# Expert stage: gate and up weights as the stationary operand, rows scaled by the norm when loaded

## The chip, the cores and the metric

The kernel runs on one core of a Trainium2 chip. The core has TensorE (PE; its weight loads are listed as PEld), VectorE (DVE), ScalarE (ACT), GpSimd (POOL) and the queue of SyncE (SP), which only issues transfers. The engines run side by side and wait for each other through semaphores. The metric is the device time of one execution in microseconds (us).

## What is computed

An audio tower: 16 signals of 4000 samples are cut into tokens of 16 samples, 16 x 250 = 4000 tokens of width D = 256. A two-layer embedding, a quantized attention and a second attention with 16 heads run first. The change lies behind them, in the mixture of 8 experts, of which each token takes 2:

```python
hn = _rmsnorm(h, ln2_w)
flat = hn.reshape(b * s, d)
probs = jax.nn.softmax(flat @ Wr, axis=-1)
topv, topi = jax.lax.top_k(probs, K)
w = ...                                   # K = 2 weights, normed to 1
g = jnp.einsum('td,edf->etf', flat, Wg)   # E = 8, F = 512
u = jnp.einsum('td,edf->etf', flat, Wu)
...                                       # silu(g) * u, times Wd, summed with w, plus the residual
```

## The kernel before

Up to about 690 us a hand-written pipeline over the 16 signals does everything up to the router. For each token it leaves two rows in `x_rows` (DRAM), sorted by expert: 256 values of h before the norm, then 12 words of metadata (8 expert weights, the token's number, RS and RA, which are the norm's factor for that row and the same times AS = 1/16). The expert weights are in SBUF, each split in two f16 parts (WH, WL, WDH, WDL) and scaled by WS = 256.

The expert stage runs over TILES = 70 tiles of 128 rows of one expert each. The expert's number of a tile lies in `tile_e`; an engine that needs it reads it into a register (`expert`, `value_load`). Each engine has its own program in a fixed order, with a loop over four tiles. For tile i:

- SP (`m_load`) loads the rows into `xin` (2 buffers, semaphores m_x0, m_x1), then the 12 words into `meta` (4 buffers, m_meta0 to m_meta3). The second load first waits until the scatter of tile i-4, the last user of that buffer, has landed (m_sc0 for even tiles, m_sc1 for odd ones).
- PE transposes the rows in f32 (L861) into PSUM bank 2; DVE (L1683, L1685) splits them into xTh and xTl.
- PE multiplies: stationary are 128x128 blocks of the transposed rows, 512 columns of WH or WL stream. Six matmuls fill bank 0 (gate), six bank 1 (up) (L873).
- ACT takes SiLU of the gate with the factor RS (L1132) into `gs`; DVE multiplies by up and RA (L1691) into `ga`, 128 rows by 512.
- PE transposes `ga` in four pieces (L880) into banks 3 and 5; ACT copies them to f16 (L1137), DVE subtracts for the low part (L1698).
- PE runs 12 down matmuls of 256 columns (L888) into bank 4. ACT copies that out, times the expert's weight (L1147, `m_out`), into `yo`.
- POOL (L1731, then L1854) adds the 128 rows to `h2_rows` in DRAM by an indirect DMA, the scatter.

PE's order per tile is: down of tile i-2, gate of tile i, transposes of `ga` of tile i-1, transposes of x of tile i+1, up of tile i. After the last scatter, the sums are loaded, clipped, added and stored.

Of the kernel before, what the change touches and what calls it, by code (L numbers as in the profile page):

```python
# [93 lines left out]
def build(nc, x, tWh, tbh, tWo, tbo, tWr, tbr, aWq, abq, aWk, abk, aWv, abv, ln1, ln2, fWq, fWk, fWv, fWo,  # L94
# [9 lines left out]
    with ctx:  # L104
# [164 lines left out]
        xTh, xTl = ([c4((DC, 128), f16) for _ in range(2)] for _ in range(2))  # L269
        gs = c4((F,))  # L270
        ga = [c4((F,)) for _ in range(2)]
# [41 lines left out]
        b_lg_ps b_lmx b_lexp b_both b_cnt_ps b_dest b_scat b_h2_free  # L313
        m_dve m_counts m_maps m_zero m_fill m_x0 m_x1 m_xT_ps0 m_xT_ps1 m_xT_high m_xT m_g_ps m_u_ps m_silu m_a m_aT_ps m_aT_high
        m_aT m_y_ps m_y m_meta0 m_meta1 m_meta2 m_meta3 m_gate m_sc0 m_sc1
# [63 lines left out]
        def flat(a):  # L379
            return a.rearrange("p a b -> p (a b)")  # L380
# [7 lines left out]
        def _(sp):  # L388
            nkv = NKV * HD
            row = lambda v: v.rearrange("(o n) -> o n", o=1)  # L390

            for free, n in ((s["tok_h0"], 1), (s["tok_h1"], 1), (s["b_h2_st"], 16), (s["b_h2_free"], 1), (s["m_y"], 1),
                            (s["m_xT_ps0"], 1), (s["m_xT_ps1"], 1)):
                sp.sem_inc(free, n)
# [126 lines left out]
        def _(pe):  # L521
# [333 lines left out]

            G, U, XT, AT, Y = 0, 1, 2, (3, 5), 4

            def m_transpose_x(par, use):
                pe.wait_ge((s["m_x0"], s["m_x1"])[par], use * 16)
                for c in range(DC):  # L860
                    last = tr(bank(XT, (DC, 128))[:, c], xin[par][:, 128 * c:128 * (c + 1)], ident)  # L861
                last.then_inc((s["m_xT_ps0"], s["m_xT_ps1"])[par], 1)

            def m_up(i, par, e, which):
                if which == 0:
                    pe.wait_ge(s["m_xT"], i + 1)
                    pe.wait_ge(s["m_silu"], i)
                else:
                    pe.wait_ge(s["m_a"], i)

                for c in range(DC):
                    for n, (xp, wp) in enumerate(((xTh[par], WH), (xTh[par], WL), (xTl[par], WH))):
                        last = mm(bank((G, U)[which], (F,)), xp[:, c], flat(wp[:, ds(e, 1), c, F * which:F * (which + 1)]),  # L873
                                  start=(c == 0 and n == 0), stop=(c == DC - 1 and n == 2))
                last.then_inc((s["m_g_ps"], s["m_u_ps"])[which], 1)

            def m_transpose_a(i, par):
                pe.wait_ge(s["m_a"], i + 1)
                for c in range(FC):
                    last = tr(bank(AT[c // 2], (2, 128))[:, c % 2], ga[par][:, 128 * c:128 * (c + 1)], ident)  # L880
                last.then_inc(s["m_aT_ps"], 1)

            def m_down(i, e):
                pe.wait_ge(s["m_aT"], i + 1)
                pe.wait_ge(s["m_y"], i + 1)
                for c in range(FC):
                    for n, (ap, wp) in enumerate(((gaTh, WDH), (gaTh, WDL), (gaTl, WDH))):
                        last = mm(bank(Y, (D,)), ap[:, c], flat(wp[:, ds(e, 1), c, :]),  # L888
                                  start=(c == 0 and n == 0), stop=(c == FC - 1 and n == 2))
                last.then_inc(s["m_y_ps"], 1)  # L890
# [3 lines left out]

            def m_first_half(i, par, use, e):

                m_up(i, par, e, 0)
                if later(i):
                    m_transpose_a(i - 1, 1 - par)
                if use is not None:  # L900
                    pe.wait_ge(s["m_xT"], i + 1)
                    m_transpose_x(1 - par, use)
                m_up(i, par, e, 1)
# [3 lines left out]
            pe.wait_ge(s["m_maps"], 1)  # L907
            m_transpose_x(0, 1)
            m_first_half(0, 0, 1, expert(0))
            m_first_half(1, 1, 2, expert(1))  # L910

            def m_four_steps(j, last=False):


                e = {0: expert(4 * j), 2: expert(4 * j + 2)}
                for k in range(1, 5):
                    m_down(4 * j + (k - 1), e[k - 1])
                    m_first_half(4 * j + (k + 1), (k + 1) % 2, None if last and k == 4 else 2 * j + (k + 4) // 2, e[k + 1])
                    for n in {1: (1, 3), 2: (4,), 3: (5,), 4: ()}[k]:
                        e[n] = expert(4 * j + n)  # L920

            with pe.Fori(0, (TILES - 2) // 4 - 1) as j:
                m_four_steps(j)
            m_four_steps((TILES - 2) // 4 - 1, last=True)
            m_down(TILES - 2, expert(TILES - 2))
            m_transpose_a(TILES - 1, 1)
            m_down(TILES - 1, expert(TILES - 1))


        @block.scalar  # L930
        def _(act):
# [223 lines left out]
            act.wait_ge(s["m_maps"], 1)  # L1155
            m_silu(0, 0, 0)
# [9 lines left out]
            with act.Fori(1, (TILES - 2) // 4) as j:  # L1166
                m_four_steps(j)
            m_copy_a(TILES - 2)
            m_silu(TILES - 1, 1, TILES // 4)
            m_out(TILES - 2, 0, TILES // 4)  # L1170
            m_copy_a(TILES - 1)
            m_out(TILES - 1, 1, TILES // 4)

# [9 lines left out]
        def _(dve):  # L1183
# [4 lines left out]
            V.memset(mhalf[:], -0.5)  # L1188
            V.memset(asc[:], AS)
            V.memset(epsc[:, 0], EPS)  # L1190
# [488 lines left out]

            def m_copy_x(par, use, i):  # L1680
                dve.wait_ge((s["m_xT_ps0"], s["m_xT_ps1"])[par], use + 1)
# [5 lines left out]
            def m_gate(i, k, round_):  # L1687
                dve.wait_ge(s[f"m_meta{k}"], round_ * 16 + 16)
                dve.wait_ge(s["m_silu"], i + 1)
                dve.wait_ge(s["m_u_ps"], i + 1)  # L1690
                V.scalar_tensor_tensor(ga[k % 2], bank(1, (F,)), meta[k][:, RA - D:RA - D + 1], gs, ALU.mult,  # L1691
                                       ALU.mult).then_inc(s["m_a"], 1)

            def m_copy_a(i):
                for n in range(2):
                    dve.wait_ge(s["m_aT_high"], i * 2 + (n + 1))
                    half = slice(2 * n, 2 * n + 2)
                    last = V.tensor_tensor(gaTl[:, half], bank((3, 5)[n], (2, 128)), gaTh[:, half], ALU.subtract)  # L1698
                last.then_inc(s["m_aT"], 1)

            m_copy_x(0, 1, 0)
            m_copy_x(1, 1, 1)
            m_gate(0, 0, 0)
            with dve.Fori(0, (TILES - 2) // 4) as j:
                for k in range(1, 5):
                    i = 4 * j + k
                    m_copy_a(i - 1)
                    m_copy_x((k + 1) % 2, 2 * j + (k + 1) // 2 + 1, i + 1)
                    m_gate(i, k % 4, j + k // 4)
            m_copy_a(TILES - 2)  # L1710
            m_gate(TILES - 1, 1, TILES // 4)
            m_copy_a(TILES - 1)


# [176 lines left out]
```

## Time and profile before

| | |
|---|---|
| median of 3 runs | 1056.74 us (1056.74 to 1059.41) |
| the profiled execution, own time | 1061.98 us |
| its span | 1060.2 us |
| mean granted TensorE clock | 0.943 |
| PE / DVE / ACT / POOL busy | 906.2 / 702.9 / 526.7 / 326.7 us |

The rows below come from one profiled execution; its span is the time from its first instruction to its last. Times in the rows count from the span's start. Register operations, waits and branches run on an engine's sequencer (marked with a q behind the engine) and count as no busy time. PE's records of a matmul are longer than the distance from one matmul to the next, since matmuls are pipelined.

### The profile page before, as it was taken

To read this page: it belongs to the slowest core of one execution; us is meant where nothing else is said; L and a number is where in the kernel's file an instruction comes from. 1 tells how busy PE (TensorE), PEld (TensorE's weight loads), DVE (VectorE), ACT (ScalarE), POOL (GpSimd) and SP (SyncE) were. 2 spreads that over 40 slices of the span, in tenths; PEclk is the share of its full clock that TensorE was granted. 3 is DMA by queue.
4 is the path that set the end of the run, shared out by engine and by line. 5 is a ranking of instruction groups with operands and counts; after the bars stand their busy time and mean duration, and the time that the engine had idled before them with its cause. 6 is when DMAs were issued, how large, how long until landed. Compare 5 with 4: busy or idle time off the path is not lost.

```text
span 1060.2 us, 22719 instructions
## 1 busy us (share of the span) xinstructions
PE 906.2 (85%) x6358; PEld 592.9 (56%) x6359; DVE 702.9 (66%) x1922; ACT 526.7 (50%) x1150; POOL 326.7 (31%) x515
## 2 busy tenths in 40 slices
PE   2499984699999999999999977279999999999950
PEld 1277772556666666666656643246666666666630
DVE  4977754579999999999899864534444444444425
ACT  1477732466666666666667744223333333333320
POOL 0000001213444444444444332313333333333330
PEclk9999996699999999999999997579999999999985
DMA  5222200000111111110111113423333333333339
GB/s 140 80 64 76 79 21 0 1 2 12 31 31 31 31 31 31 30 26 27 29 31 29 28 40 103 139 58 58 61 61 52 60 61 61 55 56 61 61 50 290
DMA packets 68732, 57.96 MB, mean 55 GB/s; under 512 B 25960, under 2 KB 60426, under 8 KB 68699
## 3 DMA queue, kind: packets, MB, share of 16 engines
q1 hardware_dynamic: 45619, 35.07, 12.4%
q0 software_dynamic: 18272, 17.83, 10.1%
q10 hardware_dynamic: 4808, 4.65, 1.3%
q8 instruction: 17, 0.28, 0.1%
q14 instruction: 16, 0.13, 0.0%
HBM read 29.76 MB, written 27.18 MB: 54 GB/s over the span
## 4 chain that ended last, share of the span: by engine, by line
PE 70%; DVE 12%; DMA 6%; issue 4%; ACT 4%; SPq 2%; POOL 1%; DVEq 0%; ACTq 0%; POOLq 0%
PE bank L873 17%; PE bank L888 9%; PE bank L602 4%; PE bank L564 4%; PE bank L710 4%; PE bank L748 3%; PE bank L735 3%; PE bank L732 3%; PE bank L675 3%; PE bank L880 3%; PE bank L706 3%; PE bank L773 2%; DVE pool L1262 2%; PE bank L628 2%; PE bank L791 2%
## 5 line engine op out<-in xcount | busy, mean ns | idle before, releaser
L873 PE MATMUL bank<-WH,pool 128*128 x560 | 190.6, 381 | 1.5 <-DVE pool L1685 1.1
L1698 DVE TENSOR_TENSOR pool<-bank,pool 128x256 f16<-128x256 f32 x140 | 52.9, 420 | 167.3 <-ACT pool L1137 167.3
L1473 DVE TENSOR_REDUCE pool<-bank 125x4 f32<-125x500 f32 x192 | 125.2, 674 | 15.1 <-PE bank L710 9.1
L1854 POOL DMA_INDIRECT h_rows<-pool x70 | 108.9, 1555 | 24.2 <-issue 24.2
L1046 ACT ACTIVATE pool<-bank 125x500 f32<-125x500 f32 x192 | 106.9, 613 | 10.4 <-PE bank L735 9.8
L888 PE MATMUL bank<-pool 128*128 x840 | 105.2, 274 | 2.0 <-DVE pool L1698 1.4
L873 PE MATMUL bank<-WL,pool 128*128 x280 | 106.7, 381 | 0.0
L564 PE MATMUL bank<-pool 128*128 128x256 f16 x768 | 91.6, 277 | 9.0 <-DVE pool L1262 9.0
L888 PEld LDWEIGHTS bank<-pool 128*128 128x128 f16 x840 | 75.8, 97 | 36.3 <-issue 26.1
L1147 ACT ACTIVATE pool<-bank,pool 128x256 f32<-128x256 f32 x70 | 33.2, 474 | 125.6 <-PE bank L888 125.6
L1731 POOL TENSOR_TENSOR gate_p<-mhalf 1x1 f32<-1x1 f32 x134 | 26.4, 197 | 220.1 <-DMA h_rows<-pool 129.5
L1736 POOL TENSOR_TENSOR pool<-pool,mhalf 125x2 f32<-125x2 f32 x32 | 27.7, 865 | 211.4 <-DVE pool L1356 211.4
L564 PEld LDWEIGHTS bank<-pool 128*128 128x128 f16 x768 | 75.1, 99 | 25.5 <-issue 9.2
L1814 POOL DMA_INDIRECT x_rows<-pool x64 | 79.9, 1249 | 20.4 <-issue 20.4
L1137 ACT ACTIVATE pool<-bank 128x256 f16<-128x256 f32 x140 | 46.1, 381 | 78.1 <-PE bank L880 78.1
L873 PEld LDWEIGHTS bank<-WH,pool 128*128 128x128 f16 x560 | 55.1, 98 | 53.2 <-issue 3.5
L710 PE MATMUL bank<-pool 128*128 128x250 f16 x384 | 74.4, 275 | 4.8 <-DVE pool L1473 2.8
L735 PE MATMUL bank<-pool 128*128 128x500 f16 x192 | 73.6, 397 | 0.4 <-ACT pool L1046 0.2
L983 ACT ACTIVATE pool<-bank,bqk 128x250 f16<-128x250 f32 x64 | 26.6, 466 | 70.0 <-PE bank L602 70.0
L710 PEld LDWEIGHTS bank<-pool 128*128 128x128 f16 x384 | 36.5, 99 | 41.3 <-ACT pool L1037 14.5
L732 PE MATMUL bank<-maskkb,identb 125*128 125x500 bf16 x128 | 50.6, 395 | 8.5 <-DMA pool<-pool 5.9
L1691 DVE SCALAR_TENSOR_TENSOR pool<-bank,pool 128x512 f32<-128x512 f32 x70 | 51.9, 742 | 1.1 <-ACT pool L1132 0.9
(260 smaller groups left out, 1995.5 us busy)
## 6 DMA issues: line engine op xcount, KB each, us to landing
pool<-x_rows SPq DMA_DIRECT2D x70, 128.0 KB, 2.3
pool<-in_L_ffn_Wg SPq DMA_DIRECT2D x16, 256.0 KB, 2.6
pool<-in_L_ffn_Wu SPq DMA_DIRECT2D x16, 256.0 KB, 2.9
pool<-in_L_ffn_Wd SPq DMA_DIRECT2D x8, 512.0 KB, 3.4
h_rows<-pool SPq DMA_DIRECT2D x16, 250.0 KB
pool<-h_rows SPq DMA_DIRECT2D x8, 448.0 KB
out<-pool ACTq DMA_DIRECT2D x8, 448.0 KB
pool<-x_rows SPq DMA_DIRECT2D x70, 6.0 KB, 1.6
```

The lines of the kernel that those rows point to most:

```text
L564: mm(o, hp[par][:, at:at + FULL], wp[:, m, :], start=(m == 0 and n == 0), stop=False)
L710: last = mm(o[:, j], QTs[:, (2 * two + j) * QT + t], KTs[:, g * QT + k:(g + 2) * QT:QT, 0:T], start=(t != k), stop=True, skip_group_check= ...
L732: mm(o, identb[0:T, :], maskkb[0:T, :].unsqueeze(1).to_broadcast([T, REP, T]), start=True, stop=False)
L735: mm(o, KTs[:, ORDER.index(g) * QT + k], QTs[:, pair * QT + t:(pair + REP) * QT:QT, 0:T], start=(t != k), stop=True).then_inc(s["b_st_ps"], 1)
L873: last = mm(bank((G, U)[which], (F,)), xp[:, c], flat(wp[:, ds(e, 1), c, F * which:F * (which + 1)]), start=(c == 0 and n == 0), stop=(c = ...
L888: last = mm(bank(Y, (D,)), ap[:, c], flat(wp[:, ds(e, 1), c, :]), start=(c == 0 and n == 0), stop=(c == FC - 1 and n == 2))
L1046: A(PT[n // NKV % 2][0:T, n % NKV], bank(RING[n % 2], (REP * T,), parts=T), ACT.Exp, scale=float(HD) ** -0.5).then_inc(s["b_exp"], 1)
L1473: V.tensor_reduce(heads_, bank(RING[n % 2], (2, 2, T), parts=T), AX.X, ALU.max).then_inc(s["b_s_max"], 1)
L1691: V.scalar_tensor_tensor(ga[k % 2], bank(1, (F,)), meta[k][:, RA - D:RA - D + 1], gs, ALU.mult, ALU.mult).then_inc(s["m_a"], 1)
L1698: last = V.tensor_tensor(gaTl[:, half], bank((3, 5)[n], (2, 128)), gaTh[:, half], ALU.subtract)
L1814: P.indirect_dma_start(out=x_rows, out_offset=bass.IndirectOffsetOnAxis(ap=dnow[0:T, k, t:t + 1], axis=0), in_=h2[0:T, t], in_offset=None) ...
L1854: P.indirect_dma_start(out=h2_rows, out_offset=bass.IndirectOffsetOnAxis(ap=meta[k].bitcast(i32)[:, NE:NE + 1], axis=0), in_=yo[par], in_o ...
```

## The change

Gate and up are computed transposed. A 128x128 block of the weights is now stationary and the 128 transposed rows of the tile stream, so that a group of 6 matmuls gives 128 of the 512 features for all 128 rows: 4 groups for gate and 4 for up, 48 matmuls of 128 columns where there were 12 of 512. The activated rows come out transposed, as the down matmuls need them, and the four transposes of `ga` are gone. A factor per row can't be applied to the transposed result by a per-partition scale. So ACT scales the loaded rows first: a new `m_scale_x` reads `xin` and `meta` and writes `xs`, which PE transposes (asc now holds WS, so RA is the norm's factor times 256). Gate, up and `gs` have two buffers each. The x load now waits for the scaling (m_xs) and not for the transposes. PE's order per tile becomes: gate of i, transposes of x of i+1, up of i, down of i-1.

```diff
@@ (the names of the semaphores, the buffers xs and gs, the value in asc: left out)
             def m_load(i, k, use):
 
                 r = sp.value_load(tile_in[0:1, ds(i, 1)], min_val=0, max_val=PADROW)
-                sp.wait_ge((s["m_xT_ps0"], s["m_xT_ps1"])[k % 2], use + 1)
+                if later(i, 1):
+                    sp.wait_ge(s["m_xs"], i - 1)
                 sp.dma_start(xin[k % 2], x_rows[ds(r, 128), 0:D]).then_inc((s["m_x0"], s["m_x1"])[k % 2], 16)
                 if not isinstance(i, int) or i >= 4:
                     sp.wait_ge((s["m_sc0"], s["m_sc1"])[k % 2], use * 16 - 16)
...
             def m_up(i, par, e, which):
                 if which == 0:
                     pe.wait_ge(s["m_xT"], i + 1)
-                    pe.wait_ge(s["m_silu"], i)
-                else:
-                    pe.wait_ge(s["m_a"], i)
-
-                for c in range(DC):
-                    for n, (xp, wp) in enumerate(((xTh[par], WH), (xTh[par], WL), (xTl[par], WH))):
-                        last = mm(bank((G, U)[which], (F,)), xp[:, c], flat(wp[:, ds(e, 1), c, F * which:F * (which + 1)]),
-                                  start=(c == 0 and n == 0), stop=(c == DC - 1 and n == 2))
+                if later(i, 1):
+                    pe.wait_ge((s["m_silu"], s["m_a"])[which], i - 1)
+                to = bank((G, U)[which][par], (FC, 128))
+                for f in range(FC):
+                    at = slice(F * which + 128 * f, F * which + 128 * (f + 1))
+                    for c in range(DC):
+                        for n, (wp, xp) in enumerate(((WH, xTh[par]), (WH, xTl[par]), (WL, xTh[par]))):
+                            last = mm(to[:, f], flat(wp[:, ds(e, 1), c, at]), xp[:, c],
+                                      start=(c == 0 and n == 0), stop=(c == DC - 1 and n == 2))
                 last.then_inc((s["m_g_ps"], s["m_u_ps"])[which], 1)
...
-            def m_transpose_a(i, par):
-                pe.wait_ge(s["m_a"], i + 1)
-                for c in range(FC):
-                    last = tr(bank(AT[c // 2], (2, 128))[:, c % 2], ga[par][:, 128 * c:128 * (c + 1)], ident)
-                last.then_inc(s["m_aT_ps"], 1)
...
             def m_four_steps(j, last=False):
...
-                e = {0: expert(4 * j), 2: expert(4 * j + 2)}
+                e = {1: expert(4 * j + 1)}
                 for k in range(1, 5):
-                    m_down(4 * j + (k - 1), e[k - 1])
-                    m_first_half(4 * j + (k + 1), (k + 1) % 2, None if last and k == 4 else 2 * j + (k + 4) // 2, e[k + 1])
-                    for n in {1: (1, 3), 2: (4,), 3: (5,), 4: ()}[k]:
-                        e[n] = expert(4 * j + n)
+                    e[k + 1] = expert(4 * j + k + 1)
+                    m_first_half(4 * j + k + 1, (k + 1) % 2, e[k + 1], more=not (last and k == 4))
+                    m_down(4 * j + k, e[k])
...
-            def m_silu(i, k, round_):
+            def m_scale_x(i, k, round_):
+                act.wait_ge((s["m_x0"], s["m_x1"])[k % 2], 32 * round_ + 16 * (k // 2) + 16)
                 act.wait_ge(s[f"m_meta{k}"], round_ * 16 + 16)
+                if later(i, 1):
+                    act.wait_ge(s["m_xT_ps"], i - 1)
+                A(xs[k % 2], xin[k % 2], ACT.Copy, scale=meta[k][:, RA - D:RA - D + 1]).then_inc(s["m_xs"], 1)
+
+            def m_silu(i, k):
                 act.wait_ge(s["m_g_ps"], i + 1)
-                act.wait_ge(s["m_a"], i)
-                A(gs, bank(0, (F,)), ACT.Silu, scale=meta[k][:, RS - D:RS - D + 1]).then_inc(s["m_silu"], 1)
-
-            def m_copy_a(i):
-                act.wait_ge(s["m_aT_ps"], i + 1)
-                for n in range(2):
-                    A(gaTh[:, 2 * n:2 * n + 2], bank((3, 5)[n], (2, 128)), ACT.Copy).then_inc(s["m_aT_high"], 1)
+                if later(i, 1):
+                    act.wait_ge(s["m_a"], i - 1)
+                A(gs[k % 2], bank((0, 3)[k % 2], (F,)), ACT.Silu, scale=1.0 / WS).then_inc(s["m_silu"], 1)
+
+            def m_copy_a(i, k):
+                act.wait_ge(s["m_a"], i + 1)
+                if later(i):
+                    act.wait_ge(s["m_y_ps"], i)
+                A(flat(gaTh), ga[k % 2], ACT.Copy).then_inc(s["m_aT_high"], 1)
...
-            def m_four_steps(j):
+            def m_four_steps(j, last=False):
                 for k in range(4):
                     i = 4 * j + k
-                    m_copy_a(i)
-                    m_silu(i + 1, (k + 1) % 4, j + (k + 1) // 4)
+                    m_copy_a(i, k)
+                    m_silu(i + 1, k + 1)
+                    if not (last and k == 3):
+                        m_scale_x(i + 3, (k + 3) % 4, j + (k + 3) // 4)
                     m_out(i, k, j)
```

Two places show what stands in the engines' programs. The first is PE's loop over four tiles, at the head of a gate group; ISA and REGISTER_ALU are register operations that compute the address of the next weight block (the profile calls them FUSED_REGOPS and ALU_OP). Before, the whole gate group:

```order
L873 ISA [waits m_silu,m_xT]
L873 MATMUL bank<-WH,pool 128x512
L873 REGISTER_ALU
L873 MATMUL bank<-WL,pool 128x512
L873 MATMUL bank<-WH,pool 128x512
L873 ISA
L873 MATMUL bank<-WH,pool 128x512
L873 REGISTER_ALU
L873 MATMUL bank<-WL,pool 128x512
L873 MATMUL bank<-WH,pool 128x512
```

And in the changed kernel the first half of a gate group, 12 of its 24 matmuls:

```order
L877 ISA [waits m_silu,m_xT]
L877 MATMUL bank<-pool,WH 128x128 x2
L877 REGISTER_ALU
L877 MATMUL bank<-pool,WL 128x128
L877 ISA
L877 MATMUL bank<-pool,WH 128x128 x2
L877 REGISTER_ALU
L877 MATMUL bank<-pool,WL 128x128
L877 ISA
L877 MATMUL bank<-pool,WH 128x128 x2
L877 REGISTER_ALU
L877 MATMUL bank<-pool,WL 128x128
```

The same six products per feature block now have two register operations for each three matmuls of 128 columns, where they had two for each three of 512.

The second place is ACT's program for a tile i outside the loop, before:

```order
L1137 ACTIVATE pool<-bank 128x256 [waits m_aT_ps]
L1137 ACTIVATE pool<-bank 128x256
L1132 ACTIVATE pool<-bank,pool 128x512 [waits m_a,m_g_ps,m_meta1]
L1142 TENSOR_LOAD tile_e
L1142 ISA x2
L1147 ISA [waits m_sc0,m_meta0,m_y_ps]
L1147 ACTIVATE pool<-bank,pool 128x256
```

And in the changed kernel (L1126 is the new scaling, L1148 the output copy, L1143 the reading of the expert's number for it):

```order
L1138 ACTIVATE pool<-pool 128x512 [waits m_y_ps,m_a]
L1132 ACTIVATE pool<-bank 128x512 [waits m_a,m_g_ps]
L1126 ACTIVATE pool<-pool 128x256 [waits m_xT_ps,m_meta3,m_x1]
L1143 TENSOR_LOAD tile_e
L1143 ISA x2
L1148 ISA [waits m_sc0,m_meta0,m_y_ps]
L1148 ACTIVATE pool<-bank,pool 128x256
```

The SiLU no longer waits for metadata. The scaling of tile i+3, which waits for the metadata of that tile, stands between the SiLU of tile i+1 and the output copy of tile i.

## Rows read from the trace of the kernel before

**Rows 1.** The page, part 1: busy time, share of the span, instructions.

```profile
PE 906.2 (85%) x6358; PEld 592.9 (56%) x6359; DVE 702.9 (66%) x1922; ACT 526.7 (50%) x1150; POOL 326.7 (31%) x515
```

**Rows 2.** Line L1147 in 705 to 1030: count, ns min/median/max, first and last start.

```profile
L1147 ACT ACTIVATE pool<-bank,pool x70: 474/474/477, 706.9 to 1024.0; 128x256 f32<-128x256 f32 x70
```

**Rows 3.** The chain that ended last, in order of time: start, duration, what.

```profile
723.80 1.56 PE bank L888 x12
725.36 1.29 PE bank L873 x6
726.66 0.44 PE bank L880 x4
727.10 0.22 PE bank L861 x2
727.31 1.29 PE bank L873 x6
728.61 1.34 PE bank L888 x12
```

**Rows 4.** Stretches: length, busy per engine (PE, PEld, DVE, ACT, POOL), clock, DMA.

```profile
640.00:660.00 20.00, 15.46 (x65) 6.13 (x65) 7.88 (x29) 10.52 (x22) 5.16 (x11) 0.66 0.33 100
850.00:900.00 50.00, 50.00 (x328) 31.93 (x327) 23.59 (x55) 18.82 (x44) 19.09 (x22) 1.00 0.36 57
```

**Rows 5.** Timeline of PE around 317: start, duration, line, tiles, count.

```profile
317.17 0.60 PE L690 MATMUL bank<-identh,pool 125*128 125x125 f16 x8
317.61 0.38 PE L732 MATMUL bank<-maskkb,identb 125*128 125x500 bf16 x1
```

**Rows 6.** PE's sequencer: L888 in 724.00:724.66, L873 in 724.98:725.36, L893 in 726.5:728.1.

```profile
L888 PEldq FUSED_REGOPS  x6: 46/46/46, 724.0 to 724.6; - x6
...
L873 PEldq FUSED_REGOPS  x2: 46/46/46, 725.0 to 725.2; - x2
L873 PEldq ALU_OP  x2: 32/32/32, 725.1 to 725.3; - x2
...
L893 PEldq TENSOR_LOAD <-tile_e x2: 296/297/298, 726.7 to 727.4; - x2
```

**Rows 7.** Groups by line: count, busy us, mean ns, idle before.

```profile
L1132 ACT ACTIVATE pool<-bank,pool 128x512 f32<-128x512 f32 x70 | 48.4, 692 | 0.0
...
L1063 ACT ACTIVATE pool<-pool 125x256 f32<-125x256 f32 x32 | 13.0, 412 | 7.9 <-DVE pool L1539 7.9
...
L873 PEld LDWEIGHTS bank<-WH,pool 128*128 128x128 f16 x560 | 55.1, 98 | 53.2 <-issue 3.5
```

**Rows 8.** Timelines of ACT, POOL and SP for two tiles: start, duration, line.

```profile
804.01 0.47 ACT L1147 ACTIVATE pool<-bank,pool 128x256 f32<-128x256 f32 x1 [1.73 <-PE bank L888]
...
808.85 0.47 ACT L1147 ACTIVATE pool<-bank,pool 128x256 f32<-128x256 f32 x1 [1.99 <-PE bank L888]
...
804.98 1.55 POOL L1854 DMA_INDIRECT h_rows<-pool  x1 [0.23 <-issue]
...
810.24 1.57 POOL L1854 DMA_INDIRECT h_rows<-pool  x1 [0.46 <-issue]
...
809.00 0.33 SPq L501 DMA_DIRECT2D pool<-x_rows  x1
...
814.27 0.33 SPq L501 DMA_DIRECT2D pool<-x_rows  x1
```

**Rows 9.** Scatters (L1854) and metadata loads (L501) in 705 to 1030, issue to landing.

```profile
L1854 POOL DMA_INDIRECT h_rows<-pool x70: 1552/1553/1640, 708.2 to 1027.0; - x70
...
DMA to landing us min/median/max: 3.7/3.9/4.5
...
L501 SPq DMA_DIRECT2D pool<-x_rows x66: 332/333/337, 712.3 to 1012.1; - x66
...
DMA to landing us min/median/max: 1.5/1.6/2.8
```

**Rows 10.** ACT's sequencer, L1142 in 801.0 to 802.2: expert number for an output copy.

```profile
L1142 ACTq FUSED_REGOPS  x2: 37/94/152, 801.2 to 801.6; - x2
...
L1142 ACTq SEQ_ASSERT  x1: 18/18/18, 801.8 to 801.8; - x1
```

More of the change, by code:

```diff
@@ L269, in build @@
         xTh, xTl = ([c4((DC, 128), f16) for _ in range(2)] for _ in range(2))
-        gs = c4((F,))
+        xs = [c4((D,)) for _ in range(2)]
+        gs = [c4((F,)) for _ in range(2)]
         ga = [c4((F,)) for _ in range(2)]
@@ L390, in _ @@
             row = lambda v: v.rearrange("(o n) -> o n", o=1)
-            for free, n in ((s["tok_h0"], 1), (s["tok_h1"], 1), (s["b_h2_st"], 16), (s["b_h2_free"], 1), (s["m_y"], 1),
-                            (s["m_xT_ps0"], 1), (s["m_xT_ps1"], 1)):
+            for free, n in ((s["tok_h0"], 1), (s["tok_h1"], 1), (s["b_h2_st"], 16), (s["b_h2_free"], 1), (s["m_y"], 1)):
                 sp.sem_inc(free, n)
@@ L885, in m_down @@
                 pe.wait_ge(s["m_y"], i + 1)
-                for c in range(FC):
+                for f in range(FC):
                     for n, (ap, wp) in enumerate(((gaTh, WDH), (gaTh, WDL), (gaTl, WDH))):
-                        last = mm(bank(Y, (D,)), ap[:, c], flat(wp[:, ds(e, 1), c, :]),
-                                  start=(c == 0 and n == 0), stop=(c == FC - 1 and n == 2))
+                        last = mm(bank(Y, (D,)), ap[:, f], flat(wp[:, ds(e, 1), f, :]),
+                                  start=(f == 0 and n == 0), stop=(f == FC - 1 and n == 2))
                 last.then_inc(s["m_y_ps"], 1)
@@ L893, in expert, with m_first_half @@
                 return pe.value_load(tile_e[0:1, ds(i, 1)], min_val=0, max_val=NE - 1)
-            def m_first_half(i, par, use, e):
+            def m_first_half(i, par, e, more=True):
                 m_up(i, par, e, 0)
[L898 to L902, printed above, removed]
+                if more:
+                    m_transpose_x(i + 1, 1 - par)
                 m_up(i, par, e, 1)
@@ L1155, in _ @@
             act.wait_ge(s["m_maps"], 1)
-            m_silu(0, 0, 0)
-            def m_four_steps(j):
+            m_scale_x(0, 0, 0)
+            m_scale_x(1, 1, 0)
+            m_silu(0, 0)
+            m_scale_x(2, 2, 0)
+            def m_four_steps(j, last=False):
                 for k in range(4):
                     i = 4 * j + k
-                    m_copy_a(i)
-                    m_silu(i + 1, (k + 1) % 4, j + (k + 1) // 4)
+                    m_copy_a(i, k)
+                    m_silu(i + 1, k + 1)
+                    if not (last and k == 3):
+                        m_scale_x(i + 3, (k + 3) % 4, j + (k + 3) // 4)
                     m_out(i, k, j)
             m_four_steps(0)
-            with act.Fori(1, (TILES - 2) // 4) as j:
+            with act.Fori(1, TILES // 4 - 1) as j:
                 m_four_steps(j)
-            m_copy_a(TILES - 2)
-            m_silu(TILES - 1, 1, TILES // 4)
+            m_four_steps(TILES // 4 - 1, last=True)
+            m_copy_a(TILES - 2, 0)
+            m_silu(TILES - 1, 1)
             m_out(TILES - 2, 0, TILES // 4)
-            m_copy_a(TILES - 1)
+            m_copy_a(TILES - 1, 1)
             m_out(TILES - 1, 1, TILES // 4)
@@ L1677, in _, with m_copy_x @@
             ch.end()
[L1680 to L1681 removed]
+            def m_copy_x(i, par):
+                dve.wait_ge(s["m_xT_ps"], i + 1)
                 x_ps = bank(2, (DC * 128,))
@@ L1685, in m_copy_x, with m_gate, m_copy_a @@
                 V.tensor_tensor(flat(xTl[par]), x_ps, flat(xTh[par]), ALU.subtract).then_inc(s["m_xT"], 1)
-            def m_gate(i, k, round_):
-                dve.wait_ge(s[f"m_meta{k}"], round_ * 16 + 16)
+            def m_gate(i, par):
                 dve.wait_ge(s["m_silu"], i + 1)
                 dve.wait_ge(s["m_u_ps"], i + 1)
-                V.scalar_tensor_tensor(ga[k % 2], bank(1, (F,)), meta[k][:, RA - D:RA - D + 1], gs, ALU.mult,
+                V.scalar_tensor_tensor(ga[par], bank((1, 5)[par], (F,)), AS / WS, gs[par], ALU.mult,
                                        ALU.mult).then_inc(s["m_a"], 1)
[L1694 to L1712, printed above, removed]
+            def m_copy_a(i, par):
+                dve.wait_ge(s["m_aT_high"], i + 1)
+                V.tensor_tensor(flat(gaTl), ga[par], flat(gaTh), ALU.subtract).then_inc(s["m_aT"], 1)
+            m_copy_x(0, 0)
+            m_copy_x(1, 1)
+            m_gate(0, 0)
+            with dve.Fori(0, (TILES - 2) // 2) as j:
+                for k in range(2):
+                    i = 2 * j + k
+                    m_copy_x(i + 2, k)
+                    m_copy_a(i, k)
+                    m_gate(i + 1, 1 - k)
+            m_copy_a(TILES - 2, 0)
+            m_gate(TILES - 1, 1)
+            m_copy_a(TILES - 1, 1)
             for i in range(NPAIR):
```

25 lines of the change are left out of this document (13 added, 12 removed).

## The prediction

> **What bounds the kernel now.** The page comes first: TensorE (PE) is busy 85% of the span, VectorE 66%, ScalarE (ACT) 50% [rows 1]. The change touches only the expert stage, so I read that stage alone. Each of its 70 tiles ends with one output copy on ACT (L1147). The first starts at 706.9 and the last at 1024.0, 69 steps of 4.60 us [rows 2]. The chain of waits through the stage is PE without a break: per tile 1.29 + 0.44 + 0.22 + 1.29 + 1.34 = 4.58 us, that is gate matmuls, four transposes of the activated rows, two of x, up matmuls, down matmuls [rows 3]. So PE sets the pace there. ACT, DVE and GpSimd (POOL) lie beside it, half idle or more, and the granted clock is 1.00 in 850 to 900 [rows 4]. One irregularity matters later. Behind each loop branch the down matmuls start late and take 1.56 us instead of 1.34 [rows 3], though nothing they wait for is late.
>
> **The change, step by step.**
>
> *PE, matmul time.* The four transposes of the activated rows go (-0.44 us). The 12 gate and up matmuls of 512 columns become 48 of 128, each with its own weight load. The nearest row is eight 125-column matmuls in a row, each with a load of 128 columns, in 0.60 us, with the next matmul 0.44 us after their first [rows 5]: 0.055 us each, loads hidden. For 128 columns I take 0.056, so 48 need 2.69 us against 2 x 1.29, +0.11. PE's matmul time becomes 4.58 - 0.44 + 0.11 = 4.25 us. The Trainium skill says otherwise ("TensorE: Matmul & The Clock Gate", Back-to-back issue gap): with a load before each matmul, a stream of 128 columns sustains about 81 ns each. By that 48 take 3.9 us, an estimate; the row of eight does not agree, and no longer run is in this trace.
>
> *PE, issue.* The expert's number sits in a register, so each weight block needs a register operation before it. The order shows eight per tile for the 12 gate and up matmuls now, and 32 for the 48 later, one FUSED_REGOPS and one ALU_OP for every three matmuls. In 724.00 to 724.66 PE's sequencer makes six in 0.6 us, and around 725 two kinds in turn, start to start 0.1 us each; I take 0.12 [rows 6]. Three matmuls of 128 columns stream in 0.17 us but need two such operations, 0.24. So the sequencer outlasts the array: 32 x 0.12 = 3.84 for gate and up, 8 x 0.12 = 0.96 for down. Reading an expert number from SBUF takes about 0.74 (two reads in a row begin at 726.7 and 727.4) [rows 6]. For waits and the index of the transposes I take 0.4 (four, at 0.1 each). Sum 5.94. The loop head adds one more read and the branch, about 1.1 us per four tiles, so 6.2 us per tile. The late down matmuls behind the branch are the same thing at a small size; elsewhere 512 columns cover the two register operations today.
>
> *ACT, DVE.* ACT loses two evictions of the activated rows. It gains one copy of 512 from SBUF (at most about the SiLU's 692 ns) and the scaling of x (412 ns by the nearest row, 125x256 from SBUF) [rows 7]. That is 0.69 + 0.69 + 0.41 + 0.47 = 2.3 us of work. DVE keeps its work but for the form of one subtraction; in 850 to 900 it is busy 23.6 of 50 us [rows 4], 2.2 us per tile. Neither engine is full at any pace discussed here.
>
> *The new wait.* This is the term I rest the forecast on. Now the metadata of a tile (`meta`, 12 words a row) are first needed at its SiLU, and the SyncE queue may fetch them far ahead. `meta` has four buffers: that of tile i+3 may be loaded only when the scatter of tile i-1 has landed. The new `m_scale_x` takes its factor from `meta`, and in ACT's order the scaling of tile i+3 stands **ahead of** the output copy of tile i. The scatter of tile i needs that copy. So each tile closes a ring: output copy i-1, scatter i-1, its landing, metadata load i+3, scaling i+3, output copy i. Nothing in it overlaps:
> - output copy 0.47 [rows 2];
> - end of the copy to the issue of the scatter: 804.48 to 804.98 is 0.50, and 809.32 to 810.24 is 0.92; the two kinds alternate, mean 0.7 [rows 8];
> - issue of the scatter to the issue of the metadata load that waits for it: 804.98 to 809.00 is 4.0, 810.24 to 814.27 is 4.0 [rows 8], with landings of 3.7 to 4.5 [rows 9]; I take 4.1;
> - landing of the metadata 1.6 (1.5 to 2.8) [rows 9];
> - wake-up of ACT: unseen, between 0.05 and 0.2; I take 0.1;
> - start of the scaling to the start of the output copy: at least the 0.41 of the scaling. But ACT's sequencer reads the expert's number in between: from 801.2 to 801.8, 0.6 us, then the register operation of the copy [rows 10]. Between 0.6 and 0.9, I take 0.8.
>
> Sum 7.75 us per tile. With every term at its lower end it is 7.3, at its upper end (a landing of 4.5 and 0.1 to the next issue, 1.7 for the load) 8.5. That is longer than the 6.2 of PE's issue, which therefore hides inside it: PE waits for `m_xs` at the transposes or for `m_y` at the down matmuls. The Trainium skill ("SBUF — State Buffer", The DMA setup-cost knee) gives any DMA a fixed cost of roughly 2 us. The rows give 1.6 for the metadata; by the page the ring would be 0.4 us longer and the time 26 us higher, an estimate.
>
> **The sum.** The ring binds from tile 1 to tile 66 (the last scaling is that of tile 69): 66 x (7.75 - 4.60) = +208 us. The last three tiles and the start, where x is first scaled, add about 1 us each. The tail, from the last scatter on, stays. The profiled execution took 1062.0 us, 1.8 more than its span, so 1272; the median of the runs is 5 us below it, so **1267 us**.
>
> **Rivals.**
> 1. *Only PE's issue binds* (ring shorter than 6.2, as if ACT reached the output copy before the metadata matter). 70 x (6.2 - 4.6) = +112, 1169 us. For it: the register rows are as plain as those of the ring. Against: every link of the ring has a row, and they must all be 20% too long.
> 2. *TensorE's clock falls.* PE would work 6.2 of 7.75 us. The trace grants 1.00 where PE is full, and 0.66 in 640 to 660, where its busy share is 77% [rows 4]. At half the clock PE's 4.25 becomes 8.5 and passes the ring. If it stayed there: 66 x (8.5 - 4.6) = +257, about 1316; a part of the time only, 1275 to 1310.
> 3. *The other side: faster.* If register operations were hidden behind matmuls and the ring were under 4.6, PE's 4.25 would set the pace: 70 x (4.25 - 4.58) = -23, 1034 us. It needs both, and the point from which it decides is a ring under 4.6 us, while the scatter's landing alone takes 3.9.
> 4. *Weight loads bind.* If a matmul had to wait for its own load, whose record lasts 98 ns [rows 7], 48 would take 4.7 us and a tile 4.7 + 1.34 + 0.22 = 6.3: +118, 1175 us, if nothing else bound. The row of eight speaks against it. The Trainium skill's 81 ns (same page and section as above) would make this 5.45 per tile and 1113 us, an estimate.
>
> **How the numbers follow.** Chances: ring 0.82, PE's issue alone 0.07, clock fallen for most of the stage 0.06, weight loads alone 0.02, faster 0.02, a balance by luck 0.01. The range of the ring from its bounds is 1235 (7.3) to 1317 (8.5), with both ends unlikely, since terms would all have to err one way. I give 1225 to 1312, which leaves out 0.05 of the ring case, half of the clock case and the others, 0.2 in all. A measurement of this kernel tells about 0.3% (3 us) from no change. Faster 0.02, within 0.3% 0.01, slower 0.97.
>
> **What would show it.** In the profile after: output copies about 7.7 us apart; ACT's scaling waiting for the metadata DMA, ahead of the output copy, nearly every tile; metadata loads issued right at the landing of the scatter before; PE with gaps at the transposes of x or ahead of the down matmuls; inside a group of 24 matmuls three taking 0.24 us and not 0.17. Wrong would be: a step near 6.2 (ring overestimated), 24 matmuls in 1.35 us (register operations hidden), or a granted clock under 1 through the stage.

## The result and the profile after

The changed kernel takes 1264.91 us (median of 4 runs, 1264.13 to 1266.54) against 1058.08 us (4 runs beside it on the same chip): ratio 1.195, 95% interval 1.191 to 1.198. The prediction of 1267 us was 2 us too high. The profiled execution has a span of 1264.7 us, 204.5 longer than before.

Busy time, after, which answers to [rows 1]:

```profile
PE 994.2 (79%) x8598; PEld 709.4 (56%) x8599; DVE 702.7 (56%) x1852; ACT 547.6 (43%) x1150; POOL 334.3 (26%) x515
```

No engine took over. The shares of PE, DVE, ACT and POOL all fell, and their busy times changed by 10% at most; only the weight loads grew more (592.9 to 709.4 us, by 20%), and their share stayed at 56%. The time must be in a chain that crosses engines. The output copies (now L1148), after, answer to [rows 2]:

```profile
L1148 ACT ACTIVATE pool<-bank,pool x70: 474/474/477, 704.7 to 1228.5; 128x256 f32<-128x256 f32 x70
```

From first to last 523.8 us, where it was 317.1. Copy 66 starts at 1215.31, so tiles 1 to 66 take 7.74 us each, and the last three 4.4. The 36 us behind the last copy are as before. So nearly the whole difference is the step of tiles 1 to 66.

What one step is made of stands in the timelines of ACT, POOL and SP, after (start, duration, line, idle before and its releaser), as in [rows 8]:

```profile
1006.36 0.47 ACT L1148 ACTIVATE pool<-bank,pool 128x256 f32<-128x256 f32 x1 [0.30 <-issue]
...
1012.78 0.51 ACT L1126 ACTIVATE pool<-pool 128x256 f32<-128x256 f32 x1 [4.85 <-DMA pool<-x_rows]
1013.60 0.48 ACT L1148 ACTIVATE pool<-bank,pool 128x256 f32<-128x256 f32 x1 [0.31 <-issue]
...
1007.26 1.55 POOL L1857 DMA_INDIRECT h_rows<-pool  x1 [0.16 <-issue]
...
1011.07 0.33 SPq L502 DMA_DIRECT2D pool<-x_rows  x1
```

Read them in the order of time: the output copy at 1006.36 ends at 1006.83; the scatter goes out at 1007.26; 3.81 us later SP issues the metadata load that waited for its landing; 1.71 us later the scaling (L1126) starts; 0.82 us later the next output copy. That is a step of 7.24 us. Long and short steps alternate, 8.1 and 7.4 us on average: in every second one the scatter goes out 0.95 and not 0.44 us behind the copy, and the metadata load 4.17 and not 3.92 us behind the scatter. The waits of 800 to 1200, after (line, what it waited for, us, times, longest), show the same from each engine's side:

```profile
POOL gate_p L1734 <- ACT pool L1148: 283.6, 51, 5.9
DVE pool L1690 <- PE bank L864: 258.1, 51, 6.0
ACT pool L1126 <- issue: 146.7, 27, 6.0
ACT pool L1126 <- DMA pool<-x_rows: 134.4, 25, 6.2
PEld bank L864 <- ACT pool L1126: 72.7, 44, 2.4
```

ACT waits ahead of the scaling in 52 tiles of 52. Half of these waits are booked as "issue", for which the profile names no releaser. They are as long as the others (6.0 against 6.2 us), and both kinds are gone in the run below in which the scaling needs no metadata, so I read them as the same wait. PE waits for the scaling at its transposes, DVE for those transposes, POOL for the output copy.

The stretches of the stage, after, answer to [rows 4] (length, busy per engine, granted clock, DMA share, GB/s):

```profile
850.00:950.00 100.00, 77.44 (x788) 60.23 (x788) 28.49 (x52) 26.20 (x52) 23.82 (x26) 0.91 0.23 35
...
1050.00:1150.00 100.00, 77.48 (x787) 61.13 (x786) 28.14 (x52) 26.10 (x52) 24.16 (x26) 0.90 0.23 35
```

### The profile page after: what moved, and what is told of

It reads as the page before. It is cut to its first block, busy times and chain, and to the rows that moved or that the text cites. A ratio compares the mean times of both kernels' runs of the same rounds, so it can differ in the third digit from the quotient of the medians.

```text
span 1264.7 us, 28754 instructions
## 1 busy us (share of the span) xinstructions
PE 994.2 (79%) x8598; PEld 709.4 (56%) x8599; DVE 702.7 (56%) x1852; ACT 547.6 (43%) x1150; POOL 334.3 (26%) x515
## 4 chain that ended last, share of the span: by engine, by line
PE 35%; issue 28%; DMA 13%; DVE 10%; ACT 6%; POOLq 2%; POOL 2%; ACTq 2%; SPq 1%; DVEq 0%
DMA h_rows<-pool 8%; PE bank L603 3%; PE bank L565 3%; PE bank L711 3%; PE bank L749 3%; PE bank L736 2%; DMA pool<-x_rows 2%; PE bank L733 2%; PE bank L676 2%; PE bank L707 2%; PE bank L774 2%; PE bank L629 2%; DVE pool L1269 2%; ACT pool L1148 1%; PE bank L758 1%
## 5 line engine op out<-in xcount | busy, mean ns | idle before, releaser
L877 PE MATMUL bank<-pool,WH 128*128 128x128 f16 x2240 | 277.1, 234 | 35.6 <-issue 34.4
L877 PE MATMUL bank<-pool,WL 128*128 128x128 f16 x1120 | 250.8, 231 | 0.0
L1690 DVE CAST pool<-bank 128x256 f16<-128x256 f32 x70 | 29.7, 425 | 346.2 <-PE bank L864 346.2
L877 PEld LDWEIGHTS bank<-pool,WH 128*128 x2240 | 156.6, 103 | 94.0 <-issue 52.5
L1126 ACT ACTIVATE pool<-pool 128x256 f32<-128x256 f32 x70 | 35.5, 507 | 367.3 <-issue 184.3
L886 PE MATMUL bank<-pool 128*128 x840 | 116.3, 293 | 4.7 <-DVE pool L1702 2.3
L877 PEld LDWEIGHTS bank<-pool,WL 128*128 x1120 | 115.2, 103 | 0.5
L864 PE MATMUL bank<-C,pool 128*128 128x128 f32 x140 | 32.2, 314 | 99.8 <-ACT pool L1126 99.8
L886 PEld LDWEIGHTS bank<-pool 128*128 128x128 f16 x840 | 83.8, 106 | 27.1 <-issue 12.5
L565 PEld LDWEIGHTS bank<-pool 128*128 128x128 f16 x768 | 75.0, 99 | 25.4 <-issue 9.2
L864 PEld LDWEIGHTS bank<-C,pool 128*128 128x128 f32 x140 | 14.8, 148 | 109.9 <-ACT pool L1126 87.6
L711 PEld LDWEIGHTS bank<-pool 128*128 128x128 f16 x384 | 36.5, 99 | 41.3 <-ACT pool L1030 14.5
```

Of the source, the lines that this page charges most:

```text
L565: mm(o, hp[par][:, at:at + FULL], wp[:, m, :], start=(m == 0 and n == 0), stop=False)
L711: last = mm(o[:, j], QTs[:, (2 * two + j) * QT + t], KTs[:, g * QT + k:(g + 2) * QT:QT, 0:T], start=(t != k), stop=True, skip_group_check= ...
L864: last = tr(bank(XT, (DC, 128))[:, c], xs[par][:, 128 * c:128 * (c + 1)], ident)
L877: last = mm(to[:, f], flat(wp[:, ds(e, 1), c, at]), xp[:, c], start=(c == 0 and n == 0), stop=(c == DC - 1 and n == 2))
L886: last = mm(bank(Y, (D,)), ap[:, f], flat(wp[:, ds(e, 1), f, :]), start=(f == 0 and n == 0), stop=(f == FC - 1 and n == 2))
```

## The experiments

Each ratio is against the kernel before, run beside the kernel named (medians 1057.66 to 1060.43). In kernels with the second repair the line numbers of ACT, VectorE and POOL are one lower: L1125 is the scaling there and L1147 the output copy.

### Is it the ring? Output copy first

```diff
@@ ACT, m_four_steps
                     m_silu(i + 1, k + 1)
+                    m_out(i, k, j)
                     if not (last and k == 3):
                         m_scale_x(i + 3, (k + 3) % 4, j + (k + 3) // 4)
-                    m_out(i, k, j)
```

> The changed kernel with one edit on ScalarE: the output copy of tile i stands ahead of the scaling of tile i+3. The same work on every engine. Theory (ring): the wait for the metadata no longer holds the output copy, one turn of the ring now spans two tiles (7.75 / 2 = 3.9 us), and what is left is TensorE's issue with 6.2 us per tile: about 1169 us (1150 to 1190). Rival (TensorE itself needs the 7.75 us, by its issue, its weight loads or a lower clock): nothing changes, 1265 us.

Measured: 1180.03 us (1178.60 to 1183.68), ratio 1.114 (1.111 to 1.117). Two rows exchanged on ACT give back 85 us. The chain that ended last, 1000 to 1014, in this kernel (start, duration, what):

```profile
999.91 2.04 PE bank L877 x24
1001.95 0.41 PE bank L864 x2
1002.35 1.76 PE bank L877 x24
1004.11 0.00 issue
1004.12 1.50 PE bank L886 x12
1005.61 0.36 issue
1005.97 2.04 PE bank L877 x24
```

No DMA is left in it. A step is gate 2.04, transposes 0.41, up 1.76, down 1.50, 0.36 of issue, 1.6 behind every loop branch: 6.4 us on average. The ring was the limit, and under it lies PE's issue.

### The other end of the same ring: the factor comes with the rows

```diff
@@ SP, m_load
-                sp.dma_start(xin[k % 2], x_rows[ds(r, 128), 0:D]).then_inc((s["m_x0"], s["m_x1"])[k % 2], 16)
+                sp.dma_start(xin[k % 2], x_rows[ds(r, 128), :]).then_inc((s["m_x0"], s["m_x1"])[k % 2], 16)
@@ ACT, m_scale_x
-                act.wait_ge(s[f"m_meta{k}"], round_ * 16 + 16)
...
-                A(xs[k % 2], xin[k % 2], ACT.Copy, scale=meta[k][:, RA - D:RA - D + 1]).then_inc(s["m_xs"], 1)
+                A(xs[k % 2], xin[k % 2][:, 0:D], ACT.Copy, scale=xin[k % 2][:, RA:RA + 1]).then_inc(s["m_xs"], 1)
```

(Left out: `xin` gets 12 words more per row.)

> The changed kernel with the order of ScalarE kept, but the row's factor comes with the row: the x load takes all 268 words of a row into xin, and the scaling reads its factor there and waits for no metadata. Theory (ring): same as moving the scaling, about 6.2 us per tile, 1169 us (1150 to 1190). Rival (TensorE itself): 1265 us. A third possibility, that the SyncE queue holds the x load behind a metadata load that waits for a scatter: x of tile i+3 stands behind the metadata of tile i+2, which waits for scatter i-2, so a turn spans two tiles and this would not show.

Measured: 1179.18 us (1177.58 to 1180.20), ratio 1.111 (1.109 to 1.114). ACT's order is untouched and the same time is given back. So neither order nor metadata alone cost it, only both together. With both repairs at once:

> The changed kernel with both repairs of the ring (output copy ahead of the scaling, and the factor loaded with the row). Theory: with either one TensorE's issue already sets the pace, so nothing is left to gain: 1180 us as with one. Rival (a rest of the ring was still in the way): below 1165 us.

Measured: 1178.97 us, ratio 1.114 (1.111 to 1.117). The repairs don't add up: either cut alone opens the ring.

### The ring alone, in the kernel of before

```diff
@@ the kernel before, ACT, m_four_steps
+                    if not (last and k == 3):
+                        act.wait_ge(s[f"m_meta{(k + 3) % 4}"], (j + (k + 3) // 4) * 16 + 16)
                     m_out(i, k, j)
```

(Left out: the last turn of the loop stands by itself, for `last`.)

> The kernel before with one wait more on ScalarE and nothing else: ahead of the output copy of tile i it waits until the metadata of tile i+3 have landed. All matmuls, transposes and buffers are those of before. Theory (ring): the ring alone makes the step 7.6 to 7.7 us (the new kernel's terms, less the scaling itself, which the reading of the expert's number covered): about 1258 us (1235 to 1275). Rival (the slowdown comes from the 48 short matmuls, and the wait rides along): 1058 us.

Measured: 1256.4 us (1256.25 and 1256.55), ratio 1.187 (1.185 to 1.190). One wait, with none of the new arithmetic, costs 199 us. Its waits in 800 to 1000:

```profile
ACT pool L1147 <- DMA pool<-x_rows: 155.8, 26, 6.5
POOL gate_p L1734 <- ACT pool L1147: 144.8, 26, 5.8
DVE pool L1701 <- ACT pool L1137: 140.7, 26, 6.0
```

From the issue of a metadata load to the next output copy it is 2.51 us on average here, and 2.52 in the changed kernel, where the scaling stands between.

### The ring without PE's register operations

In this kernel and the next ones marked so, PE takes the weights of expert 0 for every tile and reads no expert number, so that all its addresses are constants; the choice of the expert is left out. Here nothing else is changed.

```diff
@@ PE
             def expert(i):
-                return pe.value_load(tile_e[0:1, ds(i, 1)], min_val=0, max_val=NE - 1)
+                return 0
```

> The changed kernel with its order on ScalarE kept (the ring stands) and TensorE on the fixed weights of expert 0, without register operations; the choice of the expert there is left out. Theory (ring): TensorE is relieved by about 2 us per tile and the time stays, 1255 to 1270 us. Rival (TensorE's issue sets the pace): 100 us or more faster, 1165 us or less.

Measured: 1268.17 us, ratio 1.196 (1.192 to 1.199). PE's whole issue time is free under the ring.

### What is the floor without both? Output copy first, one expert

> As the kernel with the output copy ahead of the scaling, and TensorE takes the weights of expert 0 for every tile, by addresses fixed in the program: no register operation and no reading of the expert's number is left on TensorE; the choice of the expert there is left out. Theory (issue): the 2 us per tile go and TensorE's matmul time of 4.25 us per tile is left: about 1034 us (1025 to 1060). Rival (a matmul of 128 columns waits for its own weight load, 0.098 us each): 6.3 us per tile, 1175 us. The Trainium skill (TensorE: Matmul & The Clock Gate, Back-to-back issue gap) has about 81 ns for a matmul of 128 columns in a stream; an estimate by it is 5.45 us per tile, 1113 us.

Measured: 1146.41 us (1138.10 to 1152.30), ratio 1.083 (1.079 to 1.086). That is none of the times expected. PE's timeline in this kernel, of one gate group and what follows it, rules out that the array is slow at full clock (start, duration, line, count):

```profile
852.60 0.27 PE L877 MATMUL bank<-pool,WH 128*128 128x128 f16 x2
852.71 0.22 PE L877 MATMUL bank<-pool,WL 128*128 128x128 f16 x1
...
853.88 0.22 PE L877 MATMUL bank<-pool,WL 128*128 128x128 f16 x1
853.94 0.40 PE L864 MATMUL bank<-C,pool 128*128 128x128 f32 x2
```

From 852.60 to 853.94 is 1.34 us for 24 matmuls, 56 ns each. The chain of the same kernel shows what bound instead:

```profile
854.36 3.74 DMA h_rows<-pool
...
858.28 1.68 DMA pool<-x_rows
...
860.03 0.52 ACT pool L1126
...
860.59 0.45 PE bank L864 x2
861.06 0.44 DVE pool L1690
...
861.86 0.69 DVE pool L1702
862.55 0.05 issue
862.60 1.50 PE bank L886 x12
```

The output copy moved, but the scaling still waits for metadata. The transposes of x wait for the scaling, VectorE's split of x (L1690, L1692) for the transposes; the subtraction L1702 is queued behind that split, the down matmuls wait for the subtraction, and the next output copy and scatter for them. That is a ring over two tiles, 11.47 us from scatter to scatter (854.36 to 865.83), 5.7 per tile: hidden under the 6.4 of PE's issue in the first experiment, and the limit here. The mean step is 5.83. In some places of this chain PE also works at the lower clock: from 929.3 to 933.6 the granted clock is 0.60, and 24 matmuls take 2.15 us. Reordering had only stretched the ring; taking the metadata out of the scaling should cut it:

> Both repairs, and TensorE takes the fixed weights of expert 0 without register operations (the choice of the expert there is left out). With the output copy ahead alone this gave 1146 us, where the metadata load, the scaling, the copy of the activated rows and the down matmuls closed a ring over two tiles. Theory: with the factor in the row that ring opens and TensorE's matmul time of 4.25 us per tile is left: about 1034 us (1025 to 1055). Rival (scatters or loads allow no less than the 4.6 us of before, or weight loads bind): 1058 us or more.

Measured: 1064.75 us (1062.61 to 1067.80, 5 runs), ratio 1.007 (1.005 to 1.009): 82 us less than the run before, but 31 above the expectation. The step is 4.72 us. Two waits of 800 to 1000; the second, PE's, stands in every tile:

```profile
POOL gate_p L1733 <- DMA h_rows<-pool: 54.8, 22, 3.1
PEld bank L886 <- DVE pool L1701: 17.5, 43, 0.4
```

In VectorE's timeline of this kernel (start, duration, line, idle before) one sees why:

```profile
902.91 0.42 DVE L1689 CAST pool<-bank 128x256 f16<-128x256 f32 x1 [2.61 <-PE bank L864]
903.37 0.42 DVE L1691 TENSOR_TENSOR pool<-bank,pool 128x256 f16<-128x256 f32 x1
903.71 0.68 DVE L1701 TENSOR_TENSOR pool<-pool 128x512 f16<-128x512 f32 x1
904.32 0.69 DVE L1696 SCALAR_TENSOR_TENSOR pool<-bank,pool 128x512 f32<-128x512 f32 x1
```

The subtraction L1701, for which the next down matmuls wait, is queued behind the split of x (L1689, L1691), and that waits 2.61 us for transposes in the middle of PE's step. So I exchanged the two on VectorE:

```diff
@@ DVE
-                    m_copy_x(i + 2, k)
                     m_copy_a(i, k)
+                    m_copy_x(i + 2, k)
                     m_gate(i + 1, 1 - k)
```

> Both repairs and one fixed expert for PE, as in the run that took 1064.75 us (PE does not read the tile's expert, so no register operations on its sequencer; the results of the expert stage are those of expert 0), and one exchange on VectorE: the subtraction for the low half of the activated rows of tile i now stands ahead of the split of x of tile i+2. Theory: in the 1064.75 us run PE stood 0.41 us per tile ahead of the down matmuls, because VectorE's subtraction was queued behind the split of x, which waits for transposes in the middle of PE's step. With the exchange the stall goes: 1064.75 - 70 x 0.41 = 1036, range 1028 to 1050, and the prediction's 4.25 us of matmul time is then nearly reached. Rival: the scatters (one landing of 3.9 us and an issue of 1.55 us per tile) or the loads set the 4.72 us step, then 1060 to 1068 as before the exchange.

Measured: 1048.9 us (1047.13 to 1052.68), ratio 0.991 (0.988 to 0.993). The wait of PE for VectorE is gone; the step is 4.47 us, not 4.31. In this kernel's chain in 800 to 1000 the scatters now have the largest share:

```profile
by line: DMA h_rows<-pool 35.8%; PE bank L877 17.6%; issue 14.2%; PE bank L886 11.2%; DMA pool<-x_rows 8.1%; PE bank L864 2.7%; POOLq L1845 2.2%; POOL gate_p L1733 1.9%; ACT pool L1147 1.7%; ACT pool L1125 1.6%; SPq L496 1.4%; SPq L502 1.2%
```

That share overstates them. Where the chain goes straight from scatter to scatter, in 820 to 850 and in 935 to 975, the output copy had also ended only 0.1 to 0.4 us before POOL went on, about as long before as where POOL waits for the copy. PE is busy for 96 of the 100 us from 850, and PE's waits stand at the transposes of x, 705 to 1010:

```profile
ACT pool L1125 <- DMA pool<-x_rows: 12.7, 23, 1.9
PE bank L864 <- ACT pool L1125: 11.7, 22, 1.7
```

One of them, from SP's, ACT's and PE's timelines:

```profile
941.01 0.33 SPq L502 DMA_DIRECT2D pool<-x_rows  x1
942.18 0.34 SPq L499 DMA_DIRECT2D pool<-x_rows  x1
945.25 0.51 ACT L1125 ACTIVATE pool<-pool 128x256 f32<-128x256 f32 x1 [0.48 <-DMA pool<-x_rows]
945.81 0.44 PE L864 MATMUL bank<-C,pool 128*128 128x128 f32 x2 [0.47 <-ACT pool L1125]
```

SP issues the load of x (L499) behind a metadata load (L502) that waits for a scatter, so a third, weaker ring can run through SP's queue. The loads of x also land later here, in 2.0 to 4.2 us (median 2.6), where they take 2.0 in the changed kernel. Neither was tried, so which of the two costs the rest is open.

### What does a register operation cost?

```diff
@@ PE, m_up (both repairs kept)
-                        for n, (wp, xp) in enumerate(((WH, xTh[par]), (WH, xTl[par]), (WL, xTh[par]))):
+                        for n, (wp, xp) in enumerate(((WH, xTh[par]), (WH, xTl[par]), (WH, xTh[par]))):
```

The third product takes the high part of the weights again, so its correction is left out; the matmuls stay 48, the register operations of gate and up fall from 32 to 16: the ALU_OPs go, the FUSED_REGOPS stay.

> Both repairs, real experts, but the third product takes WH again and not WL: 48 matmuls of the same size with 16 register operations in place of 32 (the low part of gate and up weights is left out, and WH counted twice). Theory (each register operation costs TensorE 0.118 us as long as its sequencer is the slowest): 6.4 - 16 x 0.118 = 4.5 us per tile, 1050 us (1040 to 1085, as the matmul time is near). Rival (what costs is the 96 instructions of loads and matmuls): 1180 us, no change.

Measured: 1122.49 us, ratio 1.061 (1.058 to 1.063): 56 us less than with both repairs, where 129 were expected. Here too PE's sequencer stood ahead of the down matmuls for the subtraction, in the tile around 902 from 902.0 to 903.2. With VectorE's exchange on top:

> Both repairs and the gate and up product with the low weight part replaced by one with the high part again (so the results lack that correction; 16 register operations per tile for gate and up where the changed kernel has 32), as in the run that took 1122.49 us, and the same exchange on VectorE. Theory: that run had 5.58 us per tile, of which PE's sequencer waited 1.15 us for the low half of the activated rows; what is left, about 4.5 us, is its own work. Expected 1122.5 - 70 x 1.0 = 1052, range 1040 to 1072. Rival: the wait was slack of the sequencer, which must wait for the array anyhow; then 1110 to 1125.

Measured: 1060.42 us (1058.05 to 1064.34, 10 runs), ratio 1.001 (0.999 to 1.003). And the complete computation with both repairs and the exchange, 40 register operations:

> The complete computation with both repairs (1178.97 us) and the same exchange on VectorE. Theory: PE's sequencer with 40 register operations per tile sets the step of 6.4 us, and the subtraction is in time in either order (the up matmuls take 2.05 us there, not 1.34): no change, 1175 to 1183. Rival: the down matmuls wait for VectorE here too, then up to 70 x 0.4 us less, 1150.

Measured: 1176.76 us (1175.52 to 1180.76), ratio 1.112 (1.110 to 1.114). As expected the exchange alone gives 2 us, within the spread. The chains of these two in 800 to 1000, first with 24 register operations, then with 40:

```profile
by line: PE bank L877 60.6%; PE bank L886 28.7%; issue 5.8%; PE bank L864 4.8%
```

```profile
by line: PE bank L877 59.6%; PE bank L886 23.2%; issue 10.8%; PE bank L864 6.4%
```

Both are PE alone, and the granted clock in 800 to 1000 is 1.00 in both. Their steps, first to last output copy over 69, are 4.64 and 6.34 us. So 16 register operations cost 1.71 us, 0.107 each or more, since with 24 the array is nearly the limit again.

## Why the prediction was right, and which of its terms were not

**The ring.** Right in mechanism, place and size. Predicted against measured means over tiles 1 to 65: output copy 0.47, 0.47; to the scatter 0.7, 0.69; scatter to metadata issue 4.1, 4.04; metadata issue to scaling 1.6 + 0.1, 1.68 (the wake-up, put at 0.1 without a row, is 0.03 in the step shown above: the load lands at 1012.75, the scaling starts at 1012.78); scaling to output copy 0.8, 0.84. The measured sum is 7.73, against the 7.75 forecast. The one wait put into the old kernel gave 1256.4, so the ring needs no other part of the change. The scaling itself lengthens it by 0.01 us (2.51 against 2.52 us above), since the expert's number is read at the same time.

**The sum.** From copy 0 to copy 66 it is 510.6 us, and 304.8 before, where copy 66 starts at 1011.62: +205.9, predicted +208. For the start and the last three tiles I gave +1 us each. The start was wrong in sign: the first output copy came 2.2 us earlier (704.7 against 706.9). The last three tiles cost 0.7 more (13.15 against 12.41). Together that is, within rounding, the 204.5 us between the spans, where I had 210. That 1267 is only 2 us too high is in part luck: I took the median 5 us below the profiled execution, as before, and it was 1.6 below (1264.91 against 1266.54), which took back most of the error of 5.5 us.

**The scaling.** 412 ns taken from a 125x256 row, 507 measured:

```profile
L1126 ACT ACTIVATE pool<-pool x70: 498/507/509, 691.0 to 1214.6; 128x256 f32<-128x256 f32 x70
```

It didn't count, since the expert's number is read meanwhile and the copy can't start before that.

**PE's issue.** Predicted 6.2 us per tile, about 6.4 measured once the ring was open (1180 and 1177 us against 1169 by rival 1). The price of the operations held: gate and up take 2.04 + 1.76 = 3.80 us with 16 operations each, predicted 3.84. What was mis-sized stands beside them. The down matmuls I put at 0.96 us for their 8 operations, but their columns take longer than that: 1.50 us, and 1.31 with one expert, without any operations. For reading the expert's number I added 0.74 us, and only 0.36 us of gap shows. The experiment without register operations under the ring changed nothing, as the prediction's "hides inside it" says.

**PE's matmul time.** 0.056 us per matmul was right; the row of eight held for 24 (1.34 us). Rival 4, weight loads that bind, is thereby refuted. The Trainium skill ("TensorE: Matmul & The Clock Gate", Back-to-back issue gap) has about 81 ns for such a matmul in a stream, by which 24 take 1.9 us, an estimate; this trace does not agree. (The 1113 us that the prediction works out from it should be about 1117 by its own way of adding.)

**The clock.** The sum took no lowered clock, and a fall for most of the stage had a chance of 6 in 100. It fell in part: 0.90 to 0.96 over the stretches from 750 to 1230. So one sign that was to show the prediction wrong, a clock under 1 through the stage, did appear, without the price that went with it. Two windows of the changed kernel's PE show how:

```profile
1002.00:1004.00 2.00, 1.94 (x24) 1.38 (x23) 0.00 (x0) 0.00 (x0) 0.00 (x0) 1.00 0.47 60
1006.40:1008.90 2.50, 2.50 (x26) 2.50 (x24) 1.51 (x3) 1.52 (x3) 1.74 (x2) 0.50 0.08 26
```

The gate group runs at 1.00 (2.4 GHz). PE then waits 2.16 us for the scaling, and the up group behind it runs at 0.50 (1.2 GHz). The group takes 2.55 us (1006.38 to 1008.93), where with the output copy first it took 1.76, and I read this as costing the kernel nothing, for PE isn't the limit in the ring. Not every such wait ends so: PE waits 1.90 us ahead of 928.68 in the same kernel, and the granted clock stays at 1.00 from 928.6 to 931.6. So the mechanism of rival 2 was there, which the forecast's own case had left out; its price was not, since the fall held for part of a step only and PE's step never outgrew the ring's. In the kernel with the output copy first PE has no such wait, and the clock from 750 to 1050 is 1.00.

**Rival 3, faster.** I wrote that it needs hidden register operations and a ring under 4.6 us, and gives 1034. With both granted the time was 1064.75. The step that failed is "PE's 4.25 would set the pace": it left out VectorE's order, by which the down matmuls wait 0.41 us per tile, and PE's wait for the scaling, which waits for the load of x. With VectorE's exchange it was 1048.9. Of the remaining 15 us PE's waits for the scaling make 11.7; whether SP's queue or the slower loads of x are behind them was not tried.

No version here with the complete computation is faster than the kernel before. The best, 1176.76 us, is bound by PE's register operations.

## What to carry to other kernels

Before a transfer's result gets an earlier reader, follow what the transfer waits for: if it waits for a buffer that is freed by work queued behind the new reader on the same engine, prefetch depth becomes a ring, and its length is one issue-to-landing after another, whatever the engines' shares say. Here a cut at either of two links was enough, but look for the next longer ring behind it. And when a stationary operand with a register address is split into smaller matmuls, count register operations against columns: at 0.107 us each, against 0.056 us per 128 columns, they want some 250 columns behind each operation, an estimate from these two numbers.

## What the runs showed of the hardware that was not expected

- Twenty-four matmuls of 128 columns, each with its own load of 128x128 f16 weights, take 1.34 us with constant addresses (56 ns each, the loads' records 97 to 98 ns), at a granted clock of 1.00. With 16 register operations between them they take 2.04 us in the gate group and 1.76 in the up group, which follows two transposes.
- A granted clock of 0.50 came right behind 2.16 us of idle PE (ahead of 1006.11), where the gate group before that wait had run at 1.00; behind 1.90 us (ahead of 928.68) it stayed at 1.00.
- In the changed kernel, whose whole stage waits on them, the indirect scatters still landed in 3.6 to 5.0 us (median 3.9) and the 6 KB metadata loads in 1.5 to 2.2 (median 1.6), as before the change [rows 9]; a longer wait for them means more of them in turn, not slower ones. The Trainium skill ("SBUF — State Buffer", The DMA setup-cost knee) has roughly 2 us for a transfer's fixed cost; the loads here are 0.4 under it, the accumulating scatters about twice that.
